# First expert layer's routing moved chunk by chunk into the gated attention, with one base projection there and 39 routed tiles

**Profiler page.** One profiled execution on the slowest core, in us unless ns is written; L12 is line 12 of the kernel. 1 busy time (PEld: TensorE's weight loads), 2 busy tenths in 40 slices (PEclk: granted clock), 3 DMA queues, 4 the chain that ended last, 5 costly groups with the idle time before them and its releaser, 6 DMA issues. The chain is left out here.

```text
span 927.1 us, 17425 instructions
## 1 busy us (share of the span) xinstructions
PE 659.6 (71%) x5816; PEld 486.8 (53%) x5816; DVE 577.6 (62%) x1242; ACT 446.5 (48%) x585; POOL 466.2 (50%) x529
## 2 busy tenths in 40 slices
PE   3999999435931999992388888874359419999930
PEld 1445544234931999992134444442249319999920
DVE  3878767667620666671459989766666206667616
ACT  1454466384830777771232222201748307777714
POOL 5944531147774366663214433413478743666630
PEclk9999999756975999997579999987559759999975
DMA  6900000002212233320200000000022121333209
GB/s 199 266 5 1 0 1 0 1 6 72 68 52 63 59 90 92 91 83 26 69 23 24 23 23 23 1 0 1 6 73 68 49 64 56 91 93 93 80 29 272
DMA packets 70430, 54.03 MB, mean 58 GB/s; under 512 B 9040, under 2 KB 63824, under 8 KB 70096
## 3 DMA queue, kind: packets, MB, share of 16 engines
q1 hardware_dynamic: 54864, 30.34, 12.6%
q0 software_dynamic: 9216, 18.96, 6.0%
q10 hardware_dynamic: 6272, 3.68, 1.3%
HBM read 29.80 MB, written 25.26 MB: 59 GB/s over the span
## 5 line engine op out<-in xcount | busy, mean ns | idle before, releaser
L1417 POOL DMA_INDIRECT yt<-ffn_ys,ffn_xg x160 | 162.0, 1013 | 110.5 <-DVE ffn_ys L1618 84.9
L1457 ACT ACTIVATE ffn_hs<-ffn_psH,scal 128x1024 f32<-128x1024 f32 x112 | 124.8, 1114 | 140.3 <-PE ffn_psH L1697 85.7
L1711 PE MATMUL ffn_psY<-W,ffn_hh 128*128 (+1 forms) x1792 | 170.1, 220 | 3.7 <-DVE ffn_hl L1604 3.7
L1711 PE MATMUL ffn_psY<-W,ffn_hl 128*128 (+1 forms) x896 | 162.2, 220 | 0.0
L1604 DVE SCALAR_TENSOR_TENSOR ffn_hl<-ffn_hs,scal,ffn_hh 128x1024 f16<-128x1024 f32 x112 | 143.9, 1285 | 28.6 <-ACT ffn_hh L1463 25.9
L1399 POOL DMA_INDIRECT xg<-ffn_xs,ffn_slots x128 | 136.6, 1067 | 39.4 <-issue 36.9
L1711 PEld LDWEIGHTS ffn_psY<-W,ffn_hh 128*128 128x128 f16 x1792 | 147.5, 98 | 9.5 <-issue 2.3
L1463 ACT ACTIVATE ffn_hh<-ffn_hs,scal 128x1024 f16<-128x1024 f32 x112 | 128.6, 1149 | 3.6
L1693 PE MATMUL ffn_psH<-ffn_xT,W 128*128 128x256 f16 x960 | 118.2, 273 | 0.0
L1693 PEld LDWEIGHTS ffn_psH<-ffn_xT,W 128*128 x960 | 88.4, 98 | 11.2 <-issue 0.7
L1711 PEld LDWEIGHTS ffn_psY<-W,ffn_hl 128*128 128x128 f16 x896 | 88.2, 98 | 0.0
(11 more groups left out here) (208 smaller groups left out, 1123.8 us busy)
## 6 DMA issues: line engine op xcount, KB each, us to landing
ffn_xg<-xg SPq DMA_DIRECT2D x80, 129.0 KB
staged_w<-in_exp_w SPq DMA_DIRECT2D x16, 256.0 KB, 6.0
rows<-yt SPq DMA_DIRECT2D x16, 256.0 KB, 3.0
fin_rows<-yt SPq DMA_DIRECT2D x16, 256.0 KB, 4.8
yt<-ffn_ys,ffn_xg POOLq DMA_INDIRECT x160
xg<-filler SPq DMA_DIRECT2D x16, 129.0 KB
X<-in_x SPq DMA_DIRECT2D x8, 256.0 KB, 4.7
xg<-ffn_xs,ffn_slots POOLq DMA_INDIRECT x128, 2.3
```

What stands on the lines that cost most here:

```text
L1417: pool.indirect_dma_start(out=yt_d, out_offset=bass.IndirectOffsetOnAxis(ap=xg[:, k % LOADS, t, 2 * D:].bitcast(u32), axis=0), in_=ys[:, k ...
L1457: act.activation(hs[:, i % 2], psH[i % 2][:], ACT.Silu, scale=scal[:, 3:4]).then_inc(silued, 1)
L1711: last = pe.matmul(psY[i % 2][:, t * D:(t + 1) * D], h[:, i % RING, rows], w, start=(c == 0 and k == 0), stop=(c == FC - 1 and k == 2))
```

**Starting point.**

| stretch of the span (us) | length | PE busy | DVE busy | ACT busy | GpSimd busy | PE clock |
|---|---|---|---|---|---|---|
| 46 to 93, gated attention | 47 | 46.3 | 37.1 | 23.3 | 20.6 | 1.00 |
| 93 to 139, gated attention | 46 | 44.5 | 32.1 | 24.4 | 20.5 | 1.00 |
| 185 to 209, routing | 24 | 8.4 | 14.7 | 19.5 | 10.5 | 0.50 |
| 209 to 232, routing, first base tile | 23 | 11.7 | 16.3 | 9.5 | 18.2 | 0.61 |
| 232 to 255, base tiles | 23 | 23.0 | 15.8 | 19.9 | 18.3 | 1.00 |
| 255 to 301, end of base tiles, wait | 46 | 12.9 | 7.7 | 9.5 | 28.6 | 0.64 |
| 301 to 440, routed tiles | 139 | 122.7 | 83.9 | 91.7 | 80.9 | 0.95 |
| whole span | 927.1 | 659.6 | 577.6 | 446.5 | 466.2 | |

**Reference program.**

```python
x = x + gated_attention(layernorm(x))   # per chunk of 512 tokens
x = x + experts(layernorm(x))           # all 4096 tokens
x = x + window_attention(layernorm(x))  # per chunk
x = x + experts(layernorm(x))           # same weights again

# gated attention
xn = x / max(norm(x) * D**-0.5, 1e-5) * g
uv = silu(xn @ uv_w.T); u, v, base = uv[:256], uv[256:512], uv[512:640]
q, k = rope(base * gamma + beta)
out = x * res_scale + (u * (square(relu((q @ k.T + w_rel) / sqrt(128))) @ v)) @ o_w.T

# experts: one base network for all tokens, and the two best of eight per token
base = silu(x @ base_w1) @ base_w2
top_w, top_i = top_k(softmax(x @ router_w), 2); top_w /= sum(top_w)
out = base + sum over the two of top_w * (silu(x @ exp_w1[e]) @ exp_w2[e])
```

**Patch.** The routing functions of `experts` move into a class `Router`, which works by chunk instead of by pair of chunks (pick, count and place still by pair). In the first layer chunks 0 to 6 are routed inside the steps of the gated attention, one or two steps behind it, and the scatters of chunks 0 to 3 are issued there; chunk 7 is routed between the base tiles, and the scatters of chunks 4 to 7 follow there. The second layer uses the same class with all chunks ahead of the base tiles. Turned rows and logits now share one PSUM bank. The base of the gated attention is projected once instead of twice; the swapped halves are written by ACT. The reciprocal norm there uses one wide `pow` instead of three (not shown); chunk-wise forms of the old statistics, normalisation and split are also left out of the listing. The router's weights are scaled and split apart from the experts' and earlier. The routed tiles are 39 instead of 40.

```diff
-EXP_TILES = 40
+EXP_TILES = 39
...
+TURN_AT = 2
+ROUTE_AT = 4
+COUNT_AT = 7
...
+class Router:
+    def __init__(self, rd, env, sems, bank, count_bank):
+        self.rd, self.env, self.sems = rd, env, sems
+        self.turned = bank.bitcast(fp16)
+        self.psR = bank[:, 0:T * NE]
+        self.psC = count_bank[:, 0:(PT + 1) * NE]
...
+    def scatter(self, pool, own, m, r):
+        xs, slots, result_place = self.env["xs"], self.env["slots"], self.env["result_place"]
+        scattered = self.sems["scattered"]
+        pool.wait_ge(self.sems["placed"], self.pairs(m + 1))
+        if r:
+            pool.wait_ge(scattered[0][m], 16 * PT * (self.rd + 1))
+            own(pool.tensor_copy(xs[:, self.pair_tiles(m), 2 * D:].bitcast(mybir.dt.int32),
+                                 result_place[:, r, self.pair_tiles(m)].unsqueeze(2)))
+        own.settle()
+        for t in range(m * PT, (m + 1) * PT):
+            pool.indirect_dma_start(
+                out=self.env["xg_d"], out_offset=bass.IndirectOffsetOnAxis(ap=slots[:, r, t:t + 1], axis=0),
+                in_=xs[:, t], in_offset=None).then_inc(scattered[r][m], 16)
...
+    def pick(self, dve, own, m):
+        L, L2, best, tmp, rev, key, hot, lead, cnt = (
+            self.env[k] for k in ("L", "L2", "best", "tmp", "rev", "key", "hot", "lead", "cnt"))
+        dve.wait_ge(self.sems["logits_ready"], self.chunks(2 * m + 2))
+        for r in range(TOPK):
+            src = L[:] if r == 0 else L2[:]
+            own(dve.tensor_reduce(best[:, r], src, AX.X, ALU.max))
...
+        own(dve.tensor_tensor(lead[:, self.pair_tiles(m)], best[:, 0], best[:, 1], ALU.subtract))
+        dve.tensor_tensor(cnt[:], hot[:, 0], hot[:, 1], ALU.add).then_inc(self.sems["picked"], 1)
...
+    def place(self, dve, own, m):
+        row, next_row, hot, tmp, slot, slots = (self.env[k] for k in ("row", "next_row", "hot", "tmp", "slot", "slots"))
+        dve.wait_ge(self.sems["counted"], self.pairs(m + 1))
...
+    def copy_logits(self, act, c):
+        L = self.env["L"]
+        act.wait_ge(self.sems["routed"], self.chunks(c + 1))
+        if c >= 2:
+            act.wait_ge(self.sems["picked"], self.pairs(c // 2))
+        act.activation(L[:, (c % 2) * T:(c % 2 + 1) * T].rearrange("p t e -> p (t e)"), self.psR,
+                       ACT.Copy).then_inc(self.sems["logits_ready"], 1)
...
+    def turn(self, pe, c):
+        xs, ident16 = self.env["xs"], self.env["ident16"]
+        pe.wait_ge(self.sems["split"], self.chunks(c + 1))
+        if c:
+            pe.wait_ge(self.sems["logits_ready"], self.chunks(c))
+        for t in range(T):
+            for h in range(2):
+                at = (t * 2 + h) * D
+                last = pe.transpose(self.turned[:, at:at + D], xs[:, c * T + t, h * D:(h + 1) * D], ident16[:])
+        last.then_inc(self.sems["turned_rows"], 1)
+    def route(self, pe, c):
+        xr, WR = self.env["xr"], self.env["WR"]
+        pe.wait_ge(self.sems["copied_rows"], self.chunks(c + 1))
+        for t in range(T):
+            for k, (a, b) in enumerate(((0, 0), (0, 1), (1, 0))):
+                last = pe.matmul(self.psR[:, t * NE:(t + 1) * NE], xr[:, c * T + t, a * D:(a + 1) * D], WR[:, b],
+                                 start=(k == 0), stop=(k == 2))
+        last.then_inc(self.sems["routed"], 1)
...
+    def count(self, pe, m):
+        cnt, tri16, ones16 = (self.env[k] for k in ("cnt", "tri16", "ones16"))
+        pe.wait_ge(self.sems["picked"], self.pairs(m + 1))
+        if m:
+            pe.wait_ge(self.sems["placed"], self.pairs(m))
...
-        psO = bank[7]
+        psO = bank[0]
+        router = router(bank[7][:], psAV[0])
...
             def body(n, last):
+                if 0 <= n - 1 < routed_chunks:
+                    router.find_scales(pool, own, n - 1)
                 if n + 1 < NSTEP:
                     add_skip(n + 1)
                 if n + 2 < NSTEP:
                     find_scales(n + 2)
+                if n == 0:
+                    prep.share_router(pool)
+                    pool.wait_ge(prep.filled, 16 * 2)
+                    router.mark_first(pool, own)
                 if n == LARGEST:
                     prep.share_largest(pool)
+                if n >= 4:
+                    router.scatter(pool, own, (n - 4) // 2, n % 2)
...
-                    read(prev, 4, base[:, 0], 0)
-                    read(prev, 5, base[:, 1], 1)
+                    act.wait_ge(projected.sem, projected.at(prev, 5))
                 else:
-                    for k in range(2):
-                        act.wait_ge(projected.sem, k + 1)
-                        act.activation(base[:, k], psProj[k][:], ACT.Silu).then_inc(proj_read.sem, 1)
+                    act.wait_ge(projected.sem, 1)
+                act.activation(base[:, 0], psProj[0][:], ACT.Silu)
+                act.activation(base[0:HALF_S, 1], psProj[0][HALF_S:S], ACT.Silu)
+                act.activation(base[HALF_S:S, 1], psProj[0][0:HALF_S], ACT.Silu).then_inc(proj_read.sem, 1)
...
+                if 0 <= n - 2 < routed_chunks:
+                    router.copy_logits(act, n - 2)
                 for j in range(T):
                     act.wait_ge(biased.sem, biased.at(n, j + 1))
                     act.activation(K[:, j], K[:, j], ACT.Relu).then_inc(relued.sem, 1)
                     act.wait_ge(relued.sem, relued.at(n, j + 1))
                     act.activation(K[:, j], K[:, j], ACT.Square).then_inc(squared.sem, 1)
+                if 0 <= n - 1 < routed_chunks:
+                    router.normalise(act, n - 1)
                 if not last:
                     copy_T(n + 1)
+                if 0 <= n - 1 < routed_chunks:
+                    if n == 1:
+                        act.wait_ge(prep.filled, 16 * 2)
+                    router.take_high(act, n - 1)
+                if n == 1:
+                    prep.take_router_high(act)
+                if not last:
                     silu_base(n + 1, n)
+                if 0 <= n - 1 < routed_chunks:
+                    router.copy_turned(act, n - 1)
...
                 if n >= 1:
                     add_output(n - 1)
+                if 0 <= n - 1 < routed_chunks:
+                    dve.wait_ge(layer_done.sem, layer_done.at(n - 1, 1))
+                    router.take_stats(dve, own, n - 1)
                 if n + 1 < NSTEP:
                     norm(n + 1)
+                if n >= 3 and n % 2:
+                    router.pick(dve, own, (n - 3) // 2)
                 if n + 2 < NSTEP:
                     take_stats(n + 2)
                 prepare_weights(n)
                 for e in range(2):
                     last = dve.scalar_tensor_tensor(gT[:, e], psAV[e][:], 1.0 / S, uT[:, e], ALU.mult, ALU.mult)
                 last.then_inc(gated.sem, 1)
+                if 0 <= n - 1 < routed_chunks:
+                    router.take_low(dve, n - 1)
                 if not last_step:
                     rope(n + 1, n)
+                if n == 1:
+                    prep.take_router_low(dve)
+                if n >= 3 and n % 2:
+                    router.place(dve, own, (n - 3) // 2)
...
             def turn(n):
                 pe.wait_ge(xn_ready.sem, xn_ready.at(n, 1))
+                if n >= 2:
+                    pe.wait_ge(layer_done.sem, layer_done.at(n - 2, 1))
...
-                if prev is not None:
-                    pe.wait_ge(proj_read.sem, proj_read.at(prev, 4))
-                pe.matmul(psProj[1][:], uvs[:], xnT[:], start=True, stop=True).then_inc(projected.sem, 1)
             def body(n, last_step):
+                pe.wait_ge(proj_read.sem, proj_read.at(n, 0))
                 for e in range(2):
-                    pe.wait_ge(proj_read.sem, proj_read.at(n, e - 1))
...
+                if 0 <= n - 2 < routed_chunks:
+                    if n == 2:
+                        pe.wait_ge(prep.router_ready, 1)
+                    router.route(pe, n - 2)
...
+                if n >= 4 and n % 2 == 0:
+                    pe.wait_ge(sems["placed"], (n - 4) // 2 + 1)
                 for j in range(T):
-                    if j == 2 and not last_step:
+                    if j == 3 and not last_step:
...
+                if 0 <= n - 1 < routed_chunks:
+                    if n == 1:
+                        pe.wait_ge(prep.consts, 1)
+                    router.turn(pe, n - 1)
+                if n >= 3 and n % 2:
+                    router.count(pe, (n - 3) // 2)
...
+def experts(nc, rd, first, env, sems):
...
+            if first == 0:
+                router.mark_first(pool, own)
+            for c in range(first, BATCH):
+                router.find_scales(pool, own, c)
+            if first == 0:
+                for m in range(PAIRS):
+                    router.scatter(pool, own, m, 0)
+                    if m:
+                        router.scatter(pool, own, m - 1, 1)
+                router.scatter(pool, own, PAIRS - 1, 1)
+            else:
```

(161 more changed lines are left out.)

403 lines of the change are left out of this document (199 added, 204 removed).

**Outcome.** New time over old: 1.0054, so slower.

The change makes the kernel very slightly slower: 931.57 us median (929.19 to 934.63, 19 runs) against 926.96 us before (922.58 to 930.43, 19 runs), ratio 1.0054 (95% interval 1.004 to 1.0068). A milestone is the start or the end of the named work on PE, and each stretch runs from the milestone above it.

The account below looks back on a forecast made before the run. The prediction took PE to wait around the first expert layer, held by 64 row scatters on GpSimd, rather than being the limit. Its sum was 929 - 56 - 6.5 + 20 + 3 = 890 us, range 870 to 914.

Parts of the forecast that it names:

- four terms: Summed on 929 us: 56 off before the first routed tile, 6.5 off for tiles, 20 more gated stage, 3 more second-layer routing.
- the wait for the 64 row scatters: First expert layer: 64 scatters take over 81 us and hold the first routed tile; leaving half behind takes 56 us off.
- the parts listed for it: After the gated stage: last pair placed at about 36 us, 16 scatters, two landings, a load; first routed tile about 68.
- One routed tile less in each layer: Both expert layers: each tile dropped saves some 3.2 us of PE, 6.5 us in all.
- The gated stage gets 20 us longer: Gated attention: added PE, DVE and GpSimd work, with scatters nearly filling GpSimd, taken as 20 us more.
- the slower side: Gated stage: scatters delay scales by 8 us or more per chunk, remaining scatters still wait; about 940 us, slower chance 0.03.
- the worse case: DVE in the gated stage: little slack before, then added statistics (1.1 us and more), a low half, and picks in three steps.
- PE loses a base projection: Gated stage: PE loses two 0.59 us passes against about 1.8 us of added transposes and small matmuls per chunk.
- The second layer's first placement may come 3 us later: Second expert layer: routing, now by chunk, still ends in 64 scatters; its first placement may come 3 us later.

**Why the prediction was wrong.**

890 us were predicted (870 to 914, faster by over 1% with a chance of 0.93, within 1% with 0.04), 931.57 us were measured, against 926.96 us before. The forecast was a sum of four terms on the time before. The main cause of the outcome: the gated attention grew by 56.1 us (its end went from 172.96 to 229.06 us), where 20 us had been put down, and this used up the 48.8 us that the move saved behind it. Of the 56.1 us 43 are waiting: from 20 us to the end of the stage PE idled 50.2 us, before 6.9.

- **That the wait for the 64 row scatters is what routed tiles start by, and that moving half of it saves some 56 us.** Right in kind, somewhat too large: from the end of the gated attention to the first routed tile are 74.9 us in place of 123.7, where 68 were forecast (the parts listed for it, 36 + 16 x 1.27 + 2 x 2.3 + 5, add up to 66). The base tiles start after 10.0 us (forecast 9), the last pair was placed after 43.7 us (at 272.8, forecast 36), and the first routed tile came 31.2 us behind that placement, as the rest of that sum had it (30). So what is missing is the late placement.
- **One routed tile less in each layer takes off 6.5 us.** Right: the two stretches of routed tiles are 3.7 and 3.3 us shorter.
- **The gated stage gets 20 us longer.** This step failed: the term was mis-sized, 20 us in place of 56.1. The prediction listed what each engine gets to do in the stage and how far it was from full, and put 20 us beside it without working out one wait. What happened were waits in in-order queues. Four kinds were found, three of them tested:
  - DVE waits 14.0 us for GpSimd's constants in the first step, only to copy a start row needed much later; it delays the first step by 12.2 us. With the wait put behind the second step (step 1, counted from 0) the kernel took 0.5% less time, though only 3.9 of the 12.2 us were left at the end of the stage, since the stage then met GpSimd's idle around the new all-reduce of the router's weights (5.8 us before it, 6.9 us behind it), which the wait had hidden. The prediction had not looked at the start of the stage at all.
  - Step 5 grows by 14.5 us: eight scatters stand right behind an all-reduce, 7.1 us of idle follow, ACT waits 15.6 us for the scales of the rows to be routed, and the copy for PE's next projection stands behind it in ACT's queue. With the scatters put one step later step 5 was 9.9 us shorter, and the kernel took 0.3% less time, just clear of the noise. The prediction's own words for the slower side, that scatters hold up the scales, were this mechanism, in one step in place of every step.
  - ACT splits expert weights (3.8 us) behind a copy that waits for PE. With the two exchanged, steps 6 and 7 were 3.1 and 3.5 us shorter and the kernel took 0.8% less time.
  - DVE's pick of the experts (5.2 us in step 3) stands before the gating, whose result PE needs for the output projection; step 3 grew by 6.6 us. The prediction named DVE as the worse case, with 6.3 us of waiting for PE in five chunks; from 60 us on PE now waits 17.0 us for the gating. This was not tested by a run. In step 3 two of its small operations took 1.33 and 1.31 us in place of 0.22, each beside a 1.27 us operation of GpSimd.
  - Beside the waits the stage ran at a lower clock, which the prediction did not count: the matmuls that both kernels have there took 13.4 us more in sum, at a granted clock of 0.89 in place of 1.00. No run changed the clock alone.
- **PE loses a base projection.** It does, but it brings no time: with the routing taken out of the stage again and one projection left, the steps are 18.24 us long against 18.14 with two. PE then idles 0.5 us until DVE's gating, in the time in which it used to project, and ACT has three activations in place of two.
- **The second layer's first placement may come 3 us later.** The first routed tile came 5.0 us later, and the placement is the smaller part: counted from the end of the window attention the first rows were placed 1.5 us later than before, but the first scatter started 6.4 us later. Rows were placed at 668.1 us and GpSimd scattered only at 675.2, since it had the scales of chunks 6 and 7 ahead in its queue. With the statistics of four chunks taken ahead in place of two this stretch was 7.1 us shorter and the kernel took 0.7% less time.

Put together: with the routing back out of the gated attention, the rest of the change kept, the kernel takes 1.0058 times the time before (933.8 us); as it was made it takes 1.0054. So the move as made is worth nothing net, and the rest costs half a per cent. In the profile of that kernel these are the routing by chunk (5.2 and 5.0 us more in the two layers) and 4.9 us in the gated stage, less two tiles (4.6 and 3.4); which part of the rest makes the 4.9 us is open. With all four edits together (constants, scatters, weight split, statistics of the second layer) the kernel takes 0.9813 (909.5 us), the sum of the single gains within the interval. 34.5 us of longer gated stage remain in that kernel: 7.7 in step 1 with the all-reduce, 6.6 in step 3 with the pick, and 3 to 5 in each of steps 4 to 7, whose causes are open.

**What to carry to other kernels.**

Work moved into a full stage is to be costed by what stands behind it in each in-order queue, not by the idle share of the engine: for every moved wait, ask which instruction of the old chain now comes after it. A wait that is taken away gives only what the next one behind it leaves: here 3.9 of 12.2 us at the end of the stage. Waits for things needed later (constants, a start value, statistics of later chunks) are to be put as late as their first user, and an instruction that another engine needs soon is to be put ahead of one that waits. Taking an instruction from a saturated PE gives time only if nothing else that PE waits for ends at the same moment.

**What the runs showed of the hardware.**

- An all-reduce over partitions on GpSimd takes 0.37 us in the profile, but 5.5 to 6.0 us of idle with no releaser stand before it, and 6.6 to 7.6 us before the first arithmetic operation that follows (before and after the change and in every experiment, both all-reduces where there are two). A copy and eight scatters in between ran at once (after the change: a copy at 57.8 us behind the all-reduce at 57.6, the first scatter at 147.5 behind that at 146.9), and only the arithmetic behind them paid. The first half agrees with the Trainium skill, "GPSIMD Engine Reference", Instruction dispatch, which puts the first call of a freshly loaded kernel at about 6 us with no visible instruction; the second half is shown here by rows of three kernels (6.63, 6.86 and 7.06 us). Whether the idle is code loading was not tested.
- A small DVE operation with two inputs in SBUF (128x64, fp32) took 1.33 us in place of 0.22 us when GpSimd's 1.27 us tensor_tensor had begun 0.03 us earlier, and the next one 1.31 us in the same way; the same two operations took 0.22 and 0.23 us a few us later with GpSimd idle. DVE's statistics, with one input, took 0.86 us for four both beside such a GpSimd operation (at 86.7 and 134.0 us) and with GpSimd idle (at 111.5). The Trainium skill, "SBUF — State Buffer", Who interferes with whom, says that a DVE instruction with two SBUF inputs contends with a GpSimd instruction that reads SBUF, and that one with at most one SBUF input, outside the 2-port modes, does not; by that rule, these rows agree. It did not show everywhere: beside a tensor_tensor of GpSimd on 128x4 that took 1.04 us (at 217.4 us), DVE's two-input operations took 0.24 and 0.22 us. In step 3 the two long ones make 2.2 us more than at their usual length; that they cost the kernel as much was not tested.
- After a long idle PE's next work ran at the lower of the clock's two levels: the 16 matmuls of the output projection took 3.78 us behind 6.4 us of idle, at a granted clock of 0.50 (1.2 GHz, 116.3 to 120.1 us), and 3.79 us behind 4.0 us of idle, again at 0.50. At 1.00 (2.4 GHz) they took 2.05 us, behind 0.5 us of idle and once behind 3.2 us. So the two waits cost 1.7 us each in these matmuls beyond their own length. Other rows lie between (3.62 us behind 3.2 us of idle with all four edits), so the length of one idle alone does not tell which level follows.
